# Session scores over a graph: sort masks formed by TensorE, row norms squared by ScalarE during layer 1

## The diff under test

1. For 126 of the 164 stages of set 0's sort (from stage 12 on, not next to a turn and not the last), VectorE no longer writes a mask. TensorE makes it in PSUM as (lower input key) minus (lower output key): two f32 matmuls of 512 columns with an identity, two with a negative identity, added up. A nonzero word is a set mask. To keep the keys' bits clear of tiny floats, the first bin is 12 and not 1.
2. The copies under mask of a stage are held back until the next stage's minimum and maximum have been issued.
3. The squares of the rows are summed by ScalarE, one activation of 128x128 with an accumulated sum per block, piece by piece during layer 1. The loop after layer 1 (ScalarE squares, VectorE reduces) goes.
4. The pieces of the table are cut anew (the last one has 5 bins and not 19).
5. The normalizing of the table is cut into three stretches that are interleaved with the sums of group 0's gathered rows.

```diff
-PIECES = ((129, BINS), (111, 129), (92, 111), (LOW_BINS + 1, 92), (0, 18), (18, 37), (37, 56), (56, LOW_BINS + 1))
+FIRST_BIN = 12
+FIRST_MARKED = 12
+PIECES = ((122, BINS), (97, 122), (LOW_BINS + 1, 97), (0, 22), (22, 43), (43, 60), (60, 70), (70, LOW_BINS + 1))
...
+def marked_by_pe(k, j):
+    after_turn = k > COLUMN_BITS and (j == k - 1 or (k < PHASES and j == COLUMN_BITS - 1))
+    return stage_of(k, j) >= FIRST_MARKED and not (before_turn(k, j) or after_turn or (k, j) == (PHASES, BLOCK_BITS))
+
+def swaps_held(k, j):
+    return stage_of(k, j) >= FIRST_MARKED and not before_turn(k, j) and (k, j) != (PHASES, BLOCK_BITS)
...
+            def mark(k, j):
+                s, x, bit = stage_of(k, j), turns_before(k, j), column_bit(j)
+                kin, kout = (keys[0][(s + x + n) % 2].rearrange("p (b two h) -> p b two h", two=2, h=2 ** bit)[:, :, 0, :]
+                             for n in range(2))
+                marks = pair(s % 2)
+                last = stage_before(k, j)
+                pe.wait_ge(swapped[0], halves_done(0, *stage_before(*last)))
+                pe.wait_ge(compared[0], halves_done(0, *last))
...
+                for n in range(2):
+                    pe.matmul(marks[:, n * 512:n * 512 + 512], ident[:, :], half(kin, n), start=True, stop=False,
+                              skip_group_check=True)
+                if one_direction(k, j):
+                    pe.wait_ge(lowers_made, lowers_to(k, j))
+                else:
+                    pe.wait_ge(compared[0], halves_done(0, k, j))
+                for n in range(2):
+                    made = pe.matmul(marks[:, n * 512:n * 512 + 512], minus[:, :], half(kout, n), start=False, stop=True,
+                                     skip_group_check=True)
+                made.then_inc(marks_made, 1)
...
             def store_pieces(y, stored_in, stored):
+                blocks_squared = 0
                 for k, turns in enumerate(turns_of):
                     act.wait_ge(folded[y][3], turns)
                     blocks = piece_of(y, k)
                     act.dma_start(stored_in[:, blocks, :], table_b[:, blocks, :]).then_inc(stored, 16)
+                    if y == 0:
+                        continue
+                    for j in range(2 * PIECES[k][0], 2 * PIECES[k][1]):
+
+                        wait_past(act, squared, blocks_squared - SQUARES + 1)
+                        act.activation(squares[:, blocks_squared % SQUARES, :], table_b[:, j, :], ACT.Square,
+                                       accum_out=row_scale[:, j:j + 1]).then_inc(squared, 1)
+                        blocks_squared += 1
...
-            @each_turn(act, NORM_CHUNKS // 2)
-            def _(i):
-                for k in range(2):
-                    wait_past(act, summed[k], i)
-                    blocks = bass.ds(i * (2 * NORM_BLOCKS) + k * NORM_BLOCKS, NORM_BLOCKS)
-                    act.activation(squares[k], table_b[:, blocks, :], ACT.Square).then_inc(squared[k], 1)
...
-                    for w, (a, b, c, d, above) in enumerate(pairs):
-                        dve.tensor_tensor(above, a, b, ALU.is_lt if w else ALU.is_gt).then_inc(sort_step[z], 1)
-                    yield
-                    for w, (a, b, c, d, above) in enumerate(pairs):
-                        dve.tensor_tensor(d if w else c, a, b, ALU.min).then_inc(sort_step[z], 1)
+                    if by_pe:
+                        for w, (a, b, c, d, above) in enumerate(pairs):
+                            lower = dve.tensor_tensor(d if w else c, a, b, ALU.min)
+                        if one_way:
+                            lower.then_inc(lowers_made, 1)
+                    else:
+                        for w, (a, b, c, d, above) in enumerate(pairs):
+                            dve.tensor_tensor(above, a, b, ALU.is_lt if w else ALU.is_gt).then_inc(sort_step[z], 1)
+                        yield
+                        for w, (a, b, c, d, above) in enumerate(pairs):
+                            dve.tensor_tensor(d if w else c, a, b, ALU.min).then_inc(sort_step[z], 1)
+                        compares[z] += 2 * len(pairs)
                     yield
                     for w, (a, b, c, d, above) in enumerate(pairs):
                         highest = dve.tensor_tensor(c if w else d, a, b, ALU.max)
                     highest.then_inc(compared[z], 1)
-                    compares[z] += 2 * len(pairs)
                     yield
+                    yield from swaps_before
+                steps_done = compares[z]
+                if z == 0 and swaps_held(k, j):
+                    yield HELD
                 dve.wait_ge(vals_copied[z], s + 1)
-                dve.wait_ge(sort_step[z], compares[z])
+                if by_pe:
+                    dve.wait_ge(marks_made, marks_to(k, j))
+                else:
+                    dve.wait_ge(sort_step[z], steps_done)
...
-            @each_turn(dve, NORM_CHUNKS // 2)
-            def _(i):
-                for k in range(2):
-                    dve.wait_ge(squared[k], i + 1)
-                    dve.tensor_reduce(row_scale[:, bass.ds(i * (2 * NORM_BLOCKS) + k * NORM_BLOCKS, NORM_BLOCKS)],
-                                      squares[k], AX.X, ALU.add).then_inc(summed[k], 1)
...
             step, n = steps_of(0)
+            normalize(0)
             for x in range(PARTS):
+                if x < NORM_STRETCHES:
+                    with dve.Fori(max(1, x * NORM_STRETCH), (x + 1) * NORM_STRETCH) as i:
+                        normalize(i)
                 add_part(0, 0, x, step)
```

More of the change, by code:

```diff
@@ L48 @@
 BIN_SHIFT = 24
-LAST_KEY = float(2 ** 23)
-PIECES = ((129, BINS), (111, 129), (92, 111), (LOW_BINS + 1, 92), (0, 18), (18, 37), (37, 56), (56, LOW_BINS + 1))
+FIRST_BIN = 12
+LAST_KEY = (LOW_BINS + FIRST_BIN) << BIN_SHIFT
+FIRST_MARKED = 12
+PIECES = ((122, BINS), (97, 122), (LOW_BINS + 1, 97), (0, 22), (22, 43), (43, 60), (60, 70), (70, LOW_BINS + 1))
 QUARTER = 4
@@ L89 @@
 NORM_CHUNKS = BLOCKS // NORM_BLOCKS
+NORM_STRETCHES = 3
+NORM_STRETCH = NORM_CHUNKS // 2 // NORM_STRETCHES
+assert NORM_STRETCH * NORM_STRETCHES * 2 == NORM_CHUNKS
 SESSION_GROUPS = SESSIONS // P
@@ L141, in halves_done, with one_direction, stages_to, marks_to @@
     return stage_of(k, j) + 1 + turns
+def one_direction(k, j):
+    return k <= COLUMN_BITS or j < COLUMN_BITS or k == PHASES
+def marked_by_pe(k, j):
[3 more added lines that the diff above has]
+    return stage_of(k, j) >= FIRST_MARKED and not before_turn(k, j) and (k, j) != (PHASES, BLOCK_BITS)
+def stages_to(k, j):
+    return [(y, b) for y in range(1, k + 1) for b in range(y - 1, j - 1 if y == k else -1, -1)]
+def marks_to(k, j):
+    return sum(marked_by_pe(y, b) for y, b in stages_to(k, j))
+def lowers_to(k, j):
+    return sum(marked_by_pe(y, b) and one_direction(y, b) for y, b in stages_to(k, j))
+def stage_before(k, j):
+    return (k, j + 1) if j < k - 1 else (k - 1, 0)
 def group_of(k, j, slot):
@@ L272, in bass_graph_session_scores @@
         NW = NORM_BLOCKS * DIM
-        squares = [late[:, k * NW:(k + 1) * NW].rearrange("p (j d) -> p j d", d=DIM) for k in range(2)]
-        normed = [late[:, (2 + k) * NW:(3 + k) * NW].rearrange("p (j d) -> p j d", d=DIM) for k in range(2)]
+        squares = late[:, 2 * NW:3072].rearrange("p (j d) -> p j d", d=DIM)
+        SQUARES = (3072 - 2 * NW) // DIM
+        normed = [late[:, k * NW:(k + 1) * NW].rearrange("p (j d) -> p j d", d=DIM) for k in range(2)]
         out_stage = [late[:, k * SCORE_COLS:(k + 1) * SCORE_COLS] for k in range(SCORE_SLOTS)]
@@ L303, in bass_graph_session_scores @@
         ident = sb("ident", [P, P], F32)
+        minus = sb("minus", [P, P], F32)
         ones_f = sb("ones_f", [P, P], F32)
@@ L373, in bass_graph_session_scores @@
         keys_placed = [sem(f"keys_placed{z}") for z in range(SETS)]
+        lowers_made = sem("lowers_made")
+        marks_made = sem("marks_made")
         uppers_copied = sem("uppers_copied")
@@ L401, in bass_graph_session_scores @@
         g_written = sem("g_written")
-        squared = [sem(f"squared{k}") for k in range(2)]
-        summed = [sem(f"summed{k}") for k in range(2)]
+        squared = sem("squared")
         rooted = sem("rooted")
@@ L442, in end_of @@
             low, high = PIECES[k]
-            bits = (low + 128 - LOW_BINS + 1) * 2 ** BIN_SHIFT - 1 if low >= LOW_BINS else (high + 1) * 2 ** BIN_SHIFT
+            bits = ((low + 128 - LOW_BINS + FIRST_BIN) * 2 ** BIN_SHIFT - 1 if low >= LOW_BINS
+                    else (high + FIRST_BIN) * 2 ** BIN_SHIFT)
             return struct.unpack("<f", struct.pack("<I", bits))[0]
@@ L671, in multiply, with half @@
                 last.then_inc(products[y][q % 4], 1)
-            for _ in turns(0):
-                pass
+            def mark(k, j):
[6 more added lines that the diff above has]
+                pe.wait_ge(compared[0], halves_done(0, *last))
+                def half(lowers, n):
+                    if bit == COLUMN_BITS - 1:
```

(69 more changed lines are left out.)

## The computation

```python
h, acc = emb, emb                                  # 37501 rows of 128 floats
for _ in range(2):                                 # 450000 edges (rows, cols, vals)
    h = segment_sum(vals[:, None] * h[cols], rows, num_segments=37501)
    acc = acc + h
g = acc / 3
hidden = g[items]                                  # 1024 sessions of 50 items
seq = take_along_axis(hidden, alias[:, :, None], axis=1)
sess = seq.sum(axis=1)
q, k, v = sess @ Wq.T + bq, seq @ Wk.T + bk, seq @ Wv.T + bv
w = softmax(einsum('bd,bld->bl', q, k) / sqrt(128))
select = 12 * normalize(einsum('bl,bld->bd', w, v))
scores = select @ normalize(g).T                   # 1024 x 37501
```

## The kernel as it stood

| what | value |
|---|---|
| median of 3 runs | 11484.71 us |
| profiled execution, its own time | 11470.84 us |
| its span in the trace | 11469.0 us |
| busy: PE / PEld / DVE / ACT / POOL | 56% / 49% / 68% / 11% / 67% |
| granted TensorE clock, mean of the span | 0.776 |
| granted clock in the last two of 40 slices (scores) | 9, 9 tenths |
| granted clock while set 0 is sorted, 150 to 400 us | 1.00 |
| granted clock, 1300 to 1500 us (layer 0) | 0.75, with PE busy for 118.27 of 200 us |
| sort of set 0, from its last counting matmuls to the first gather | about 150 to 1100 us |
| last fold of layer 1 ends | 10724.72 us |
| gathers for group 0 (line 589), first and last start of 48 in 10700 to 10800 us | 10737.4 and 10798.0 us |

### Its profile

How to read it: one execution, slowest core, us unless ns; L and a number is a source line. 1 busy time by engine, 2 the same in 40 slices (tenths; PEclk the granted TensorE clock), 3 DMA queues, 4 the chain that set the end, 5 groups by cost and what they waited for, 6 DMA issues and landing times.

```text
span 11469.0 us, 128374 instructions
## 1 busy us (share of the span) xinstructions
PE 6399.0 (56%) x33706; PEld 5647.2 (49%) x33706; DVE 7816.1 (68%) x18755; ACT 1291.8 (11%) x1188; POOL 7678.2 (67%) x8024
## 2 busy tenths in 40 slices
PE   3011555656565555555555555555555555555499
PEld 3011555555555555555555555555555555555344
DVE  9999999899998555555555555555555555555654
ACT  2433222222220000000000000000000000000344
POOL 0001777777777777777777777777777777777664
PEclk9855777777777778777777777777777777777799
DMA  0000222222222222222222222222222222322287
GB/s 20 0 0 19 54 55 54 53 54 53 54 54 63 62 61 62 61 62 62 62 61 58 59 58 58 58 58 58 58 59 58 58 58 58 97 62 62 62 299 296
DMA packets 801884, 763.28 MB, mean 67 GB/s; under 512 B 520979, under 2 KB 634260, under 8 KB 801430
## 3 DMA queue, kind: packets, MB, share of 16 engines
q0 software_dynamic: 256512, 525.85, 17.6%
q1 hardware_dynamic: 468050, 190.76, 5.9%
q10 hardware_dynamic: 77124, 44.34, 1.3%
HBM read 562.34 MB, written 198.00 MB: 66 GB/s over the span
## 4 chain that ended last, share of the span: by engine, by line
POOL 41%; issue 21%; PE 16%; DMA 11%; DVE 10%; ACT 1%; POOLq 0%; DVEq 0%; SPq 0%; ACTq 0%
POOL room L565 41%; PE banks L667 12%; DMA room<-in_emb,edges 5%; DMA room<-h_table,edges 5%; PE banks L746 2%; DVE table L1179 2%; DVE table L1176 2%; DVE table L1210 1%; DVE table L1213 1%; DMA out_scores<-room 1%; DVE table L1198 1%; PE banks L609 0%; PE banks L630 0%; DVE room L1490 0%; DVE table L1322 0%
## 5 line engine op out<-in xcount | busy, mean ns | idle before, releaser
L667 PE MATMUL banks<-room 128*128 128x128 f32 x30464 | 5540.7, 357 | 4107.6 <-DMA room<-h_table,edges 2024.1
L667 PEld LDWEIGHTS banks<-room 128*128 128x128 f32 x30464 | 5108.7, 262 | 4538.8 <-DMA room<-in_emb,edges 1995.8
L1322 DVE TENSOR_TENSOR table<-table,banks 128x256 f32 x7616 | 3145.5, 413 | 3308.9 <-PE banks L667 3275.9
L565 POOL DMA_INDIRECT room<-in_emb,edges x3808 | 3654.8, 960 | 2264.1 <-DMA tile_place<-tile_places 1103.9
L565 POOL DMA_INDIRECT room<-h_table,edges x3808 | 3619.6, 951 | 1177.0 <-issue 1053.8
L1297 DVE TENSOR_SCALAR room<-row_f,edges 128x256 f32<-128x256 f32 x7616 | 3171.2, 417 | 13.1 <-DMA h_table<-table 9.9
L939 ACT ACTIVATE room<-table 128x896 f32 (+1 forms) x42 | 39.8, 949 | 4805.6 <-DVE table L1322 4797.1
L589 POOL DMA_INDIRECT room<-g_table,room x400 | 402.6, 1006 | 232.1 <-issue 119.5
L746 PE MATMUL banks<-table,room 128*128 (+1 forms) x1184 | 516.8, 592 | 9.6 <-ACT room L976 9.3
L630 PE MATMUL banks<-ident,table 128*128 128x128 f32 x208 | 48.0, 419 | 780.1 <-DVE table L1182 773.2
L630 PEld LDWEIGHTS banks<-ident,table 128*128 128x128 f32 x208 | 40.4, 221 | 786.2 <-issue 455.9
(11 more groups left out here) (190 smaller groups left out, 2651.1 us busy)
## 6 DMA issues: line engine op xcount, KB each, us to landing
out_scores<-room SPq DMA_DIRECT2D x288, 512.0 KB, 3.4
room<-in_emb,edges POOLq DMA_INDIRECT x3808
room<-h_table,edges POOLq DMA_INDIRECT x3808
room<-in_emb SPq DMA_DIRECT2D x98, 192.0 KB, 2.6
edges<-sorted_edges SPq DMA_DIRECT2D x952, 12.0 KB
tile_place<-tile_places SPq DMA_DIRECT2D x952, 0.0 KB
h_table<-table ACTq DMA_DIRECT2D x4, 2432.0 KB
g_table<-table ACTq DMA_DIRECT2D x4, 2432.0 KB, 11.5
```

The lines of the kernel that those rows point to most:

```text
L565: pool.indirect_dma_start(rows[:, q % 4 * QUARTER + t, :], None, source, bass.IndirectOffsetOnAxis(edges[q // 2][:, at:at + 1], 0),).then_ ...
L667: last = pe.matmul(product_ps(q, t)[:, h * DIM:(h + 1) * DIM], places[:, (q % 2) * QUARTER + t, h * P:(h + 1) * P], rows[:, q % 4 * QUARTE ...
L1322: dve.tensor_tensor(into, into, product_ps(q, t), ALU.add).then_inc(folds[y] if t < QUARTER - 1 else folded[y][q % 4], 1)
```

## Measured

Faster: a run takes 1.6% less time than it did.

The changed kernel took 11304.45 us, the median of 4 runs (11295.98 to 11307.53), against 11486.78 us for the kernel before (4 runs, the 3 known before and one more): a ratio of 0.9839, with a 95% interval from 0.9826 to 0.9852. The profiled executions have spans of 11469.0 us before and 11294.2 us after, 174.8 us apart.

The account below looks back on a forecast made before the run. The prediction took VectorE to bound the sort and GpSimd's gathers the layers, which stay as they are. Gains of 120 + 45 + 5 = 170 us gave 11315 us, with a range of 11265 to 11395.

Parts of the forecast that it names:

- 120 for the sort: Sort of set 0: some 120 us gained, about 154 from masks leaving VectorE less about 30, if TensorE keeps up.
- 45 behind layer 1: Between layer 1 and the scores: squares leave the path, normalizing runs under group 0's gathers, about 45 us gained.
- 5 between the layers: Start of layer 1: the shorter last store frees its first gathers some 5 us earlier.
- 1.22 us per removed compare: VectorE in the sort: 126 masks leave it at 1.22 us each, worth about 154 us.
- 30 for masks read from PSUM and waits next to the turns: Sort: up to 0.1 us more per copy for masks in PSUM, plus waits at turns, about 30 us lost together.
- a TensorE that lags is busy without a pause: TensorE in the sort: if lagging, it stays busy and its clock nearly full, as in the scores; little lag expected.
- a half-speed TensorE at 6.9 us a stage: Rival in the sort: clock near half, 6.9 us per marked stage, sort loses 80 us, 11515 us; slower 0.04.
- The slack of a stage: Sort: holding the copies back gives a mask a whole stage of slack, with VectorE's stage falling to 5.1 us.
- the overlap of normalizing with group 0's gathers: After layer 1: normalizing runs under group 0's gathers, so attention starts near 10800 us, part of about 45 us gained.

## Review

### Why the prediction was right

The change made the kernel faster by 182 us between the medians and by 174.8 us between the profiled spans. The prediction had 170 us, in three terms that were found where it put them: 120 for the sort, 45 behind layer 1, 5 between the layers. They measured 132, 38 and 6. The total came closer than two of its terms, because the sort's 12 us too little and the tail's 7 us too much offset each other, and that is luck.

**The main cause is that 126 compares left VectorE, which sets the pace of the first sort, and that the copies under mask were put one stage later, so that TensorE's part is hidden.** The sort's end, the first gather, moved from 1105.9 to 973.5 us. Each half alone moves it the other way: with TensorE's masks but the copies right behind the maximum it comes at 1160.1 us (the kernel took 1.0006 times the one before), since VectorE waits 185.6 us for masks; with the copies held but all masks by VectorE at 1138.7 us (0.9994 times). With neither it is at 1105.8 us.

**The size of the sort's term.** The prediction took 1.22 us per removed compare, the mean duration of its rows, hence 154 us, and took off 30 for masks read from PSUM and waits next to the turns. Both were too large, so their errors offset each other in part. One instruction follows the other after 1.135 us, because the rows of neighbours overlap (so a stage that the prediction had at 6.3 us took 5.68 us); 116 compares of 1024 columns at 1.135 us and 20 of 512 columns at 0.60 us (the step between two such rows; ten stages sort in both directions and have two each) make 144 us. Against that stands not 30 but about 12 us to reach the measured 132. Stage by stage in the two traces, 10.6 us were lost at the 25 stages next to a turn. With the copies held but all masks by VectorE the same stages lost 10.5 us, so this loss comes with the held copies and not with TensorE's masks; by what wait was not shown. Waits for masks sum to 2.7 us over the sort. The deduction for reading the mask from PSUM was wrong altogether: copies with the mask in PSUM took 1273 and 1250 ns, with it in SBUF 1278 and 1270 ns. "VectorE: DVE Perf Modes" of the Trainium skill, in its section "Why PSUM operands drop a tier", says that an operand in PSUM caps fp32 work at the 1x mode, one result per cycle. The copies with a mask in SBUF ran no faster here, so there was no tier to lose, and the trace agrees.

**The open question, TensorE's clock.** The prediction said that a TensorE that lags is busy without a pause and so gets its clock, and priced a half-speed TensorE at 6.9 us a stage as the way to a slower kernel. It did get its clock for most of the time, but hardly lagged and was not busy without a pause: the granted clock was 0.92 from 150 to 940 us, with TensorE busy for 573 of 790 us. In the kernel whose masks VectorE writes again it was 0.53 between 700 and 800 us, with TensorE busy for 13.5 of 100. So most of the time it ran at 2.4 GHz, with stretches at 1.2. "TensorE: Matmul & The Clock Gate", also of the Trainium skill, puts it in "What's actually happening" as "the default state is throttled, and activity releases the throttle", and these rows agree. The stretches at 1.2 GHz did come, and the held copies absorbed them: without holding, one such stage made VectorE wait 2.28 us instead of 1.01, while in the changed kernel all waits for masks sum to 2.7 us. The slack of a stage, which the prediction counted on, is what carried it.

**The tail.** The prediction expected attention to start 75 us after the last fold (10800 for 10725); it started 81 us after it (10669 for 10588). The step that was off is the overlap of normalizing with group 0's gathers: the sum has no wait for them, as if their speed stayed. In the kernel before they started 1.25 us apart while squares were formed (33 steps in 41 us) and 1.43 us apart under the normalizing (35 steps in 50 us), where nothing waited for them. In the changed kernel they started 1.46 us apart under the normalizing (40 steps in 58 us), and the last sum, for which VectorE was free at 10658.9 us, waited 7.5 us for them. At 1.25 us apart the last of the 50 gathers would have started 61 us behind the first and not 70, some 8 us sooner, which is about that wait (an estimate). Of the two changes to the tail only one counts. With the squares put back after layer 1 it took 156.6 us from the start of the last fold to the first score matmul, where the kernel before took 153.3 and the changed one 115.1; with all of the table normalized ahead of the sums it took 113.4 us, no more than with the interleaving. So the squares' move is the whole of the 38 us.

**The cut of the pieces.** Layer 1's first gather came 11.9 us after layer 0's last, where it had been 17.8 us. In both traces GpSimd's first gather of layer 1 waits for the store of the table to land, 16.9 us before and 10.9 us after, which fits the shorter last store; no run undid the cut alone, so that it is the reason was not shown.

### What to carry to other kernels

When the bounding engine hands work to another, ask when the result is needed as well as how long it takes: here 3.7 us of TensorE work in place of 1.1 us of VectorE work was worth 132 us with one stage of slack, and a loss of 54 us without it. Price a removed instruction by the step from one start to the next in a timeline, since durations of overlapping rows add up to too much. Before interleaving two loops on one engine, see whether their sum or a third engine sets the end; here it was the gathers, and the order made no difference.

### What the runs showed of the hardware that was not expected

- VectorE's instructions of 128x1024 f32 last 1.22 us in the rows but start 1.135 us apart. Where the code made a compare wait for the copy right ahead of it, the step was 1.38 us, about 0.25 more; that the wait is the cause was not tested by itself.
- A mask that lies in PSUM costs a copy under mask nothing against one in SBUF (1273 ns and 1278 ns).
- Gathers issued by GpSimd slow down while VectorE normalizes: from 1.25 us to 1.43 us each within the kernel before, and to 1.46 us in the changed kernel. With the squares back after layer 1 it was again 1.25 us under the squares (40 in 50 us). The reason was not measured.
- A granted clock in a stretch without matmuls is no clock that a matmul gets. In the kernel before, the rows show 1.00 from 150 us on (the table of the profile before has the one up to 400 us), with TensorE idle for 320 us up to 486.9 us. The first 128x128 matmuls behind that pause started 213 ns apart, while the rows still showed 1.00; in later stretches the step was 213 ns at a granted 0.5 and 109 ns at 1.00.
